# Signed FFN weights kept in DRAM as two-byte values, and four row buffers at the ends of the FFN and projection stages

### Which function is being tuned?

```python
def ffn(x, weight, bias, gate_w, ics, ocs):
    routing = softmax(x @ gate_w.T, axis=1)          # 8 experts
    return x * (routing @ ics) @ sign(weight).T * (routing @ ocs) + bias
def attn_b(tokens, weight_qkv, weight_proj):         # 32 heads, 8 groups; "sequence" has length 2
    ...                                              # causal softmax over two rows
x = x + _s4(layernorm(x))
x = x + ffn(layernorm(x), ...)
x = x + attn_b(layernorm(x), ...)
x = x + ffn(layernorm(x), ...)                       # the same weights again
```

### What was edited?

The first pass of FFN 1 loads and signs the weights as before, and ScalarE's queue then stores each signed group to a DRAM scratch of bf16 values. The second pass of FFN 1 and both of FFN 2 load these and have no Sign. A slot is reloaded only after its store. At the end of FFN 1 the quarters of a tile have four buffers (two in memory of finished tiles), each refilled for the next tile right after its normalisation; at the start of FFN 2 also, with the four normalisations in four successive pieces instead of one, 11 pieces from tile to tile instead of 12, and the first tile 6 pieces later. The ring of FFN 2 has all ten slots from its start, since the row buffers moved out of it. TensorE's last transposes in FFN 1 are placed a little later.

```diff
+    g.w_scr = dr("w_scr", [64, 128, 2048], BF16, kind="Internal")
...
+    g.rx1 = [[at(f"rx1_{x}_{k}", 8192 * x + 4096 * k, [128, 1024], F32) for k in range(2)] for x in (9, 11, 13, 15)]
-    g.rq2 = [at(f"rq2_{k}", R + 4096 * (7, 4)[k], [128, 1024], F32) for k in range(2)]
+    g.rq2 = [at(f"rq2_{k}", 8192 * (13, 13, 11, 11)[k] + 4096 * (k % 2), [128, 1024], F32) for k in range(4)]
...
 def slot2(m):
-    return RINGP[(m + 6) % RING]
+    return RINGP[(m + 4) % RING]
 def end2(j):
-    return 8 + 12 * j if j < 8 else 176 + 48 * (j - 8)
+    return 14 + 11 * j if j < 8 else 176 + 48 * (j - 8)
...
# pool_prog, FFN 1
-        e.dma_start(out=g.ring[k][:], in_=g.wffn_pk.ap()[og, gr]).then_inc(g.s_w1[k], 16)
+        if RING <= m < 74:
+            e.wait_ge(g.s_wst[k], 16 * (m // RING))
+        if m < 64:
+            e.dma_start(out=g.ring[k][:], in_=g.wffn_pk.ap()[og, gr]).then_inc(g.s_w1[k], 16)
+        else:
+            if m >= 74:
+                e.wait_ge(g.s_wst[(m - 64) % RING], 16 * ((m - 64) // RING + 1))
...
+            e.dma_start(out=g.ring[k][:], in_=g.w_scr.ap()[m - 64]).then_inc(g.s_w1[k], 16)
# pool_prog, FFN 2
-        e.dma_start(out=g.ring[k][:], in_=g.wffn_pk.ap()[og, gr]).then_inc(g.s_w2[k], 16)
+        e.dma_start(out=g.ring[k][:], in_=g.w_scr.ap()[m % 64]).then_inc(g.s_w2[k], 16)
# act_prog
     def sign1(m):
         e.wait_ge(g.s_w1[m % RING], 16 * (m // RING + 1))
         e.activation(g.ring[m % RING][:], g.ring[m % RING][:], AF.Sign).then_inc(g.s_sg, 1)
+        e.wait_ge(g.s_sg, m + 1)
+        e.dma_start(out=g.w_scr.ap()[m], in_=g.ring[m % RING][:]).then_inc(g.s_wst[m % RING], 16)
-    def sign2(m):
...
# act_prog, end of FFN 1
     for t in range(8):
         rstd(g.s_var3, 8 + t + 1, 8 * (8 + t), g.lnst)
         for c in range(4):
-            q = 4 * t + c
-            normalise_quarter(8 + t, 8 * (8 + t), q, g.rq1, g.s_rq1, g.s_lq1)
-            if q + 2 < 32:
-                e.wait_ge(g.s_lq1, q + 1)
-                load_quarter(q + 2, 0, 8 + (q + 2) // 4, g.rq1, g.s_rq1)
...
+            e.activation(g.lnb[:, c * 1024:(c + 1) * 1024], rows_buffer(t, c)[:], AF.Identity,
+                         bias=g.lnst[:, o + 4:o + 5], scale=g.lnst[:, o + 3:o + 4]).then_inc(g.s_lq1, 1)
+            if c < 3 and t < 7:
+                e.wait_ge(g.s_lq1, 4 * t + c + 1)
+                load_rows(t + 1, c)
+        if t < 7:
+            e.wait_ge(g.s_lq1, 4 * t + 4)
+            load_rows(t + 1, 3)
# act_prog, second_piece
-                if off == -6:
+                if off == -7:
                     rstd(g.s_var4, var4_count(j), 8 * j, g.lnst)
-                    for c in range(4):
-                        q = 4 * j + c
-                        normalise_quarter(16 + j, 8 * j, q, g.rq2, g.s_rq2, g.s_lq2)
-                        if q + 2 < 32:
...
+                if -7 <= off <= -4:
+                    q = 4 * j + off + 7
+                    normalise_quarter(16 + j, 8 * j, q, g.rq2, g.s_rq2, g.s_lq2)
+                    if j < 7 and off < -4:
+                        e.wait_ge(g.s_lq2, q + 1)
+                        s2, P2 = tile2(j + 1)
+                        load_quarter(q + 4, 1, 2 * P2 + s2, g.rq2, g.s_rq2)
+                if off == 2 and j < 7:
...
# pe_prog
-        if first:
-            e.wait_ge(g.s_sg, M0 // 2 + m + 1)
+        if first and M0 == 0 and m < 64:
+            e.wait_ge(g.s_sg, m + 1)
+        elif first:
+            e.wait_ge((g.s_w2 if M0 else g.s_w1)[k], 16 * (m // RING + 1))
...
-            if p == 2 and gr in (3, 5):
-                end_transposes(8 + (gr - 3) // 2)
-            if p == 3 and gr in (4, 7):
-                end_transposes(10 + (gr - 4) // 3)
+            if p == 2 and gr in (3, 7):
+                end_transposes(8 + gr // 4)
+            if p == 3 and gr in (3, 7):
+                end_transposes(10 + gr // 4)
```

More of the change, by code:

```diff
@@ L230, in declare @@
     g.s_lh1 = sem("s_lh1")
+    g.s_rx1 = [sem(f"s_rx1_{k}") for k in range(2)]
     g.s_lh2 = sem("s_lh2")
@@ L251, in declare @@
     g.s_rq1 = [sem(f"s_rq1_{k}") for k in range(2)]
-    g.s_rq2 = [sem(f"s_rq2_{k}") for k in range(2)]
+    g.s_rq2 = [sem(f"s_rq2_{k}") for k in range(4)]
     g.s_w1 = [sem(f"s_w1_{k}") for k in range(RING)]
     g.s_wp = [sem(f"s_wp_{k}") for k in range(RING)]
+    g.s_wst = [sem(f"s_wst_{k}") for k in range(RING)]
     g.s_w2 = [sem(f"s_w2_{k}") for k in range(RING)]
@@ L588, in pool_prog @@
                 e.wait_ge(g.s_acc, 8 * (fo + 1))
-        e.dma_start(out=g.ring[k][:], in_=g.wffn_pk.ap()[og, gr]).then_inc(g.s_w1[k], 16)
+        if RING <= m < 74:
[5 more added lines that the diff above has]
+                e.wait_ge(g.s_wst[(m - 64) % RING], 16 * ((m - 64) // RING + 1))
+            elif m == 64:
+                for j in range(4, RING):
+                    e.wait_ge(g.s_wst[j], 16 * 6)
+            e.dma_start(out=g.ring[k][:], in_=g.w_scr.ap()[m - 64]).then_inc(g.s_w1[k], 16)
     for n in range(112):
@@ L633, in pool_prog @@
         k = slot2(m)
[L634 to L637, removed]
+        if m < RING:
+            e.wait_ge(g.s_ws, 54 + m + 1)
+            if m == 0:
+                e.wait_ge(g.s_wfp, 49)
+            elif m == 1:
+                e.wait_ge(g.s_acc, 128 + 96 + 8)
+            elif m < 9:
+                e.wait_ge(g.s_wfp, 49 + m - 1)
             else:
                 e.wait_ge(g.s_acc, 256)
-        elif m < RING:
-            e.wait_ge(g.s_lq2, 32)
         else:
@@ L746, in act_prog @@
     ln2(15)
-    def sign2(m):
-        k = slot2(m)
-        e.wait_ge(g.s_w2[k], 16 * (m // RING + 1))
-        e.activation(g.ring[k][:], g.ring[k][:], AF.Sign).then_inc(g.s_sg, 1)
     def osc_evict(M, b, src):
@@ L767, in load_quarter @@
         c = q % 4
+        k = q % len(rq)
         rows_stored(ph, i, (2 * c, 2 * c + 1))
-        e.dma_start(out=rq[q % 2][:].rearrange("t (a f) -> t a f", a=2),
+        e.dma_start(out=rq[k][:].rearrange("t (a f) -> t a f", a=2),
                     in_=bass.AP(g.r_scr, (i * 8 + 2 * c) * 65536, [[512, 128], [65536, 2], [1, 512]])
-                    ).then_inc(sems[q % 2], 16)
+                    ).then_inc(sems[k], 16)
     def load_half(ph, i, h, landed):
@@ L789, in normalise_quarter @@
             e.wait_ge(g.s_tp, 4 * (w - 1) + c + 2)
-        e.wait_ge(sems[q % 2], 16 * (q // 2 + 1))
+        k = q % len(rq)
+        e.wait_ge(sems[k], 16 * (q // len(rq) + 1))
         rows = g.lnc if 16 <= w < 24 else g.lnb
-        e.activation(rows[:, c * 1024:(c + 1) * 1024], rq[q % 2][:], AF.Identity,
+        e.activation(rows[:, c * 1024:(c + 1) * 1024], rq[k][:], AF.Identity,
                      bias=g.lnst[:, o + 4:o + 5], scale=g.lnst[:, o + 3:o + 4]).then_inc(done, 1)
@@ L832, in act_prog @@
             gr = group_sign(n, k, U)
-            if gr and 8 * (mog + (1 if last and k < 8 * len(tiles) and k >= 14 else 0)) < 128:
+            if gr and 8 * (mog + (1 if last and k < 8 * len(tiles) and k >= 14 else 0)) < 64:
                 sign1(8 * (mog + (1 if last and k >= 14 else 0)) + gr)
@@ L843, in act_prog, with rows_buffer, load_rows @@
             mog += 1
-        if not last and mog < 15 and (n == 1 if n < 3 else tiles[0] % 8 == 0):
+        if not last and mog < 7 and (n == 1 if n < 3 else tiles[0] % 8 == 0):
             for gr in range(2):
                 sign1(8 * mog + 8 + gr)
+    def rows_buffer(t, c):
+        return g.rq1[c] if c < 2 else g.rx1[min((t + 1) // 2 if t > 1 else t, 3)][c % 2]
+    def load_rows(t, c):
+        if c == 2:
+            e.wait_ge(g.s_acc, (122, 124, 126, 126, 128, 128, 128, 128)[t])
+        rows_stored(0, 8 + t, (2 * c, 2 * c + 1))
+        landed = g.s_rq1[c] if c < 2 else g.s_rx1[c % 2]
+        e.dma_start(out=rows_buffer(t, c)[:].rearrange("t (a f) -> t a f", a=2),
+                    in_=bass.AP(g.r_scr, ((8 + t) * 8 + 2 * c) * 65536, [[512, 128], [65536, 2], [1, 512]])
+                    ).then_inc(landed, 16)
     e.wait_ge(g.s_acc, 120)
-    for q in range(2):
-        load_quarter(q, 0, 8, g.rq1, g.s_rq1)
+    for c in range(4):
+        load_rows(0, c)
     for t in range(8):
@@ L853, in act_prog @@
         for c in range(4):
-            q = 4 * t + c
-            normalise_quarter(8 + t, 8 * (8 + t), q, g.rq1, g.s_rq1, g.s_lq1)
-            if q + 2 < 32:
-                e.wait_ge(g.s_lq1, q + 1)
-                load_quarter(q + 2, 0, 8 + (q + 2) // 4, g.rq1, g.s_rq1)
+            if c % 2 == 0:
+                e.wait_ge(g.s_tp, 4 * (7 + t) + c + 2)
+            e.wait_ge(g.s_rq1[c] if c < 2 else g.s_rx1[c % 2], 16 * (t + 1))
+            o = 8 * (8 + t)
+            e.activation(g.lnb[:, c * 1024:(c + 1) * 1024], rows_buffer(t, c)[:], AF.Identity,
[6 more added lines that the diff above has]
+            load_rows(t + 1, 3)
     e.wait_ge(g.s_lq1, 32)
@@ L887, in second_piece @@
             if j < 8:
-                if off == -6:
+                if off == -7:
                     rstd(g.s_var4, var4_count(j), 8 * j, g.lnst)
```

(26 more changed lines are left out.)

### What did one profiled run look like?

One profiled execution on the slowest core, in us unless ns is written; L12 is line 12 of the kernel. 1 busy time (PEld: TensorE's weight loads), 2 busy tenths in 40 slices (PEclk: granted clock), 3 DMA queues, 4 the chain that ended last, 5 costly groups with the idle time before them and its releaser, 6 DMA issues.

```text
span 4089.2 us, 55541 instructions; the slowest of 8 cores (4077.3 to 4089.2 us)
## 1 busy us (share of the span) xinstructions
PE 3854.7 (94%) x19870; PEld 1788.6 (44%) x20216; DVE 1599.2 (39%) x2533; ACT 1107.6 (27%) x1160; POOL 234.9 (6%) x449
## 2 busy tenths in 40 slices
PE   5999989999999996999999999999758899999999
PEld 3544434444444443444444444444323344444444
DVE  5676733433443343001222235555534344423223
ACT  4444433233344333000000000000233333432331
POOL 0000000000000000000000010000000000000000
PEclk9999989999999998999999999999989999999999
DMA  5887866678788777444444468787654776866674
GB/s 149 214 204 199 203 125 130 151 146 167 165 201 183 168 170 188 71 75 77 73 77 73 77 129 191 177 191 176 189 142 99 177 168 170 179 140 145 148 169 108
DMA packets 368556, 611.62 MB, mean 150 GB/s; under 512 B 158050, under 2 KB 158370, under 8 KB 366242
## 3 DMA queue, kind: packets, MB, share of 16 engines
q0 software_dynamic: 62736, 226.78, 34.5%
q1 hardware_dynamic: 271250, 314.15, 26.2%
q10 hardware_dynamic: 34304, 67.12, 5.2%
HBM read 666.91 MB, written 134.23 MB: 196 GB/s over the span
## 4 chain that ended last, share of the span: by engine, by line
PE 86%; DMA 6%; DVE 3%; ACT 2%; issue 2%; ACTq 0%; SPq 0%; DVEq 0%; POOL 0%; POOLq 0%
PE PB L1450 41%; PE PB L1528 18%; PE PB L1642 10%; PE PB L1418 10%; DMA rq<-r_scr 3%; PE PB L1661 2%; PE PB L1438 1%; DMA rh<-r_scr 1%; PE PB L1465 1%; PE PB L1383 1%; DMA ring<-wffn_pk 1%; DVE act L1091 1%; DMA r_scr<-rch 1%; ACT lnc L792 1%; ACT lnb L792 0%
## 5 line engine op out<-in xcount | busy, mean ns | idle before, releaser
L1450 PE MATMUL PB<-ring,act 128*128 128x512 bf16 x7998 | 1818.0, 382 | 46.4 <-ACT osc L755 13.2
L1450 PEld LDWEIGHTS PB<-ring,act 128*128 128x128 bf16 x8192 | 787.7, 98 | 999.4 <-issue 98.5
L1528 PE MATMUL PB<-act,wa 128*128 128x512 bf16 x3584 | 782.7, 380 | 3.7 <-DVE act L1149 3.7
L1528 PEld LDWEIGHTS PB<-act,wa 128*128 128x128 bf16 x3584 | 351.4, 98 | 428.0 <-issue 8.2
L1418 PE MATMUL PB<-ttoep,lnT 128*128 128x512 bf16 (+3 forms) x2243 | 463.8, 362 | 7.7 <-ACT ttoep L728 3.0
L1642 PE MATMUL PB<-ring,act 128*128 128x512 bf16 x2000 | 450.1, 382 | 6.5 <-DVE rch L1247 3.7
L1121 DVE TENSOR_TENSOR PB<-PB,osc 128x512 f32<-128x512 f32 x256 | 177.7, 694 | 622.7 <-PE PB L1450 589.8
L1418 PEld LDWEIGHTS PB<-ttoep,lnT 128*128 128x128 bf16 x2304 | 218.6, 98 | 247.4 <-issue 6.8
L742 ACT ACTIVATE ring<-ring 128x2048 bf16<-128x2048 bf16 x128 | 242.3, 1915 | 242.3 <-DMA ring<-wffn_pk 236.6
L1642 PEld LDWEIGHTS PB<-ring,act 128*128 128x128 bf16 x2048 | 199.7, 98 | 242.0 <-issue 9.1
L751 ACT ACTIVATE ring<-ring 128x2048 bf16<-128x2048 bf16 x128 | 242.3, 1914 | 232.0 <-DMA ring<-wffn_pk 223.9
(11 more groups left out here) (144 smaller groups left out, 1959.2 us busy)
## 6 DMA issues: line engine op xcount, KB each, us to landing
ring<-wffn_pk POOLq DMA_DIRECT2D x256, 512.0 KB, 8.8
rch<-r_scr SPq DMA_DIRECT2D x384, 256.0 KB, 4.2
r_scr<-rch SPq DMA_DIRECT2D x256, 256.0 KB, 4.4
wa<-wqkv_pk POOLq DMA_DIRECT2D x112, 512.0 KB, 6.1
xb<-x_in SPq DMA_DIRECT2D x16, 2048.0 KB, 11.1
r_scr<-xb SPq DMA_DIRECT2D x128, 256.0 KB, 2.8
rh<-r_scr ACTq DMA_DIRECT2D x32, 1024.0 KB, 6.9
rq<-r_scr ACTq DMA_DIRECT2D x64, 512.0 KB, 4.4
```

The lines of the kernel that those rows point to most:

```text
L1450: mm = e.matmul(PB[b][:], z[:, c * 128:(c + 1) * 128], g.ring[k][:, cc * 512:(cc + 1) * 512], start=(c == 0), stop=(c == CH - 1))
L1528: mm = e.matmul(PB[a_order(h, hp) % 6][:], g.wa[a_slot(n)][:, cc * 128:(cc + 1) * 128], mov, start=(c == 0), stop=(c == CH - 1))
```

### What were the times without the change?

| | value |
|---|---|
| median of 3 runs | 4095.85 us (4092.78 to 4573.35) |
| profiled execution, its own time | 4091.05 us |
| its span, slowest core | 4089.2 us (cores 4077.3 to 4089.2) |
| TensorE busy | 3854.7 us, 94% of the span |
| ScalarE busy | 1107.6 us, 27% |
| Sign activations, 2 x 128 | 242.3 + 242.3 us, mean 1.915 us |
| `ring<-wffn_pk` loads, 256 of 512 KB | 8.8 us from issue to landing |
| DMA | 611.62 MB, 150 GB/s on the mean |

### What happened to the run time?

Run time went down by 1.3%.

| | before | after |
|---|---|---|
| times at the undisturbed clock | 4089.03 to 4095.85 us | 4038.00 to 4047.73 us |
| profiled execution, its own time | 4091.05 us | 4038.0 us |
| its span, slowest core | 4089.2 us | 4036.4 us |
| ratio of times, 95% interval | | 0.987, 0.9856 to 0.9885 |

The change gains 1.3%, about 53 us, where 108 were forecast. The median over all runs of the changed kernel, 4257.18 us, counts runs in which one die was held at a lower clock, and is left out of the comparison.

The account below looks back on a forecast made before the run. TensorE was taken to bound the kernel, with gains to be had at the two joints: 28 + 58 + 22 (clock) = 108 us, so 4095.85 falls to about 3988 us, range 3945 to 4045.

Parts of the forecast that it names:

- The first pass costs nothing: First FFN 1 pass: TensorE busy 453.97 of 460 us, DMA 0.76 busy; 64 added stores of 512 KB were given no cost.
- The strongest way to the other side: First FFN 1 pass: transfers starve the weight ring some 15 us per column group, 120 us, about 4110 us; slower 0.04.
- The second joint gives 58 us of idle time: Projection to FFN 2: 58 of 91.5 idle us return, as the 62.1 us routing wait and 12.5 us signed-weight wait go.
- the wait that the forecast had put at 12.5: Second joint: TensorE's 12.5 us wait for signed weights, behind a 22.27 us load, was to go with the signs.
- The first joint gives 28 us from four buffers: FFN 1 to the heads: four buffers let loads overlap normalisations, returning 28 of 38 idle us.
- The clock returns 22 us: Both joints: the low clock costs about 12 and 32 us; with denser work half returns, 22 us.

### Why the prediction missed by half

The change has two parts: the *scratch* (signed weights stored in DRAM in the first pass of FFN 1, loaded without Sign in the three later passes) and the *row part* (four row buffers and spread normalisations at the two joints, FFN 1 to the heads and projection to FFN 2). The forecast was 3988 us, from a gain of 108 us: 28 idle us at the first joint, 58 at the second, 22 from the clock, and no cost in the first FFN pass. The measured gain is about 53 us (4095.05 x 0.013), at about 4040 us. **The main cause of the outcome is that the 64 stores of 512 KB crowd the first FFN pass: it takes 35.3 us longer (527.7 to 563.0, medians of the eight cores in one trace of each kernel), and this takes back most of what the scratch saves elsewhere, 40 us.** The stores put alone into the kernel before made it 47 us slower, 44.3 of them in that pass; with the bytes cut to 23% and every wait kept, the pass was back at 527.7 us. The stages with the two joints gained 24.9 and 65.8 us, 91 in all with the clock in it, against the 108.

- *The first pass costs nothing: its DMA engines are 0.76 busy, but a slot is stored long before its last matmul.* This step failed, and it is the larger part of the miss. TensorE was 99% busy there; from such rows one sees that no wait is there, not how far off the next one is. Four buffers carry the residual rows to DRAM and back, and their round trip (store plus load, medians of one core) went from 10.7 to 13.6 us, with single loads of 15.5 us. VectorE then adds late, and TensorE waits to reuse the bank: 26.4 us on that core, 19.2 to 26.4 over the eight, and none before. With those pauses the granted clock of the stretch fell from 1.00, the 2.4 GHz level throughout, to a mean of 0.96, part of the time at 1.2 GHz.
- *The strongest way to the other side is that the ring of weights starves.* The traffic was right and the victim wrong. Weight loads slowed down from 8.6 to 12.9 us and TensorE never waited for a slot, as argued ("a slot is stored long before its last matmul"). I had examined the deepest buffer and not the shallowest. The Trainium skill, "DMA: Bandwidth & Descriptors", section "Issuing engines are not separate DMA queues", says that transfers issued by different engines run on the same 16 DMA engines and interleave; the traces agree: with the stores alone, issued from ScalarE's queue, SyncE's round trip of a row buffer went from 10.7 to 14.7 us and GpSimd's weight loads from 8.6 to 13.6.
- *The second joint gives 58 us of idle time.* Right, in size and in its reasons. On core 0, where the forecast was read, 91.5 idle us became 33.5, and the stage shortened by 65.8 us at the median with the clock (0.90 to 0.96). The row part alone cut the wait for the routing transpose from 53.9-62.1 us over the cores to 7.6-10.0 and gave 43.8 us. The other 22.0 needed the scratch, 16.7 of them through the absence of Sign: with the row part alone TensorE still waited 9.5 to 15.0 us for signed weights, the wait that the forecast had put at 12.5. A wait of about 10 us for a bank that the in-scales reuse is new and was not forecast.
- *The first joint gives 28 us from four buffers.* This failed too. The idle time around it fell from 38.0 to 27.5 us on core 0 and from 33.9 to 29.3 on core 5. The old chain of one load after another was real, and four buffers cut TensorE's wait for normalised rows from 28.4 to 16.2 us (medians), but other waits grew, and the row part alone shortened the stretch from the second pass to the projection by only 6.7 us. The other 18.2 us gained there came with the scratch, 11.4 of them with the Signs' removal. One row load of the changed kernel still took 30.38 us. Holding back six weight loads left the stretch at 1278.6 us for 1276.0, with the wait in another place. What bounds it was not isolated; that total DMA traffic does is argued, not shown.
- *The clock returns 22 us.* Not separable in size. It rose at both joints (on core 0, 0.88 to 0.93 from 1540 to 1700 us and 0.90 to 0.96 at the second), where TensorE paused less, and fell in the first pass, where it paused more.

The row part alone took 4044.17 and 4047.25 us, a gain of about 50. The scratch saves 18.2 + 22.0 us and costs 35.3 in one pass, which leaves little that can be told from the spread of the runs. With the stores cut to 23% of their bytes, a kernel whose output is not the layer's, the whole took 4006 to 4011 us, which is close to the row part alone less the 40 us of the scratch.

### What carries over to other kernels?

Before new traffic goes into a stretch with a high DMA share, list every DMA round trip that runs there and its number of buffers; here, with the stores alone, the shallowest, four buffers with 4.0 us more per round trip, held up TensorE, while the ring of ten next to it absorbed 5.0 us more per load. A wait that an in-order engine makes for a load delays everything behind it in its program, so small operations that the busy engine needs should not stand behind such waits. And put the parts of a change on the chip one by one: here one part was worth next to nothing net, and the total did not show which. Read a gain of a few microseconds on all cores: at the first joint one core showed 0.3 us where the median of eight showed 6.7.

### What did the runs show that was not expected?

- Stores of 33.5 MB (64 of 512 KB) over one pass of 528 us lengthened it by 35 to 44 us (medians of the eight cores, in three traced kernels), at a DMA share of 0.78 for 0.67 before (580 to 1100 us, core 5).
- In the kernel with small stores, a 64 KB store in rows of 512 bytes took 9.2 us from issue to landing in that pass, and a 512 KB one 3.1 (7 of them). The large ones are each the first of a column group, issued when the DMA engines were 0.25 to 0.81 busy (6 us from the issue); five small ones issued from 663 to 683 us, with the engines busy throughout, took 10.4. So the moment of issue may weigh more than the size; size, row length and moment were not varied apart.
- Four buffers in place of two at the first joint, with the same bytes to move, nearly halved TensorE's wait for rows (28.4 to 16.2 us) but shortened the stretch by only 6.7 us of 1301.
